# Last pair of graphs: graph 1's gather from halves, a norm moved behind the second combination, the last kept state in halves

## The chip, the cores and the metric

One core of a Trainium2 chip. The time is the device time of one execution in microseconds (us); the kernel before was timed in 3 runs. TensorE (PE in the profile, PEld for its weight loads), VectorE (DVE), ScalarE (ACT), GpSimd (POOL) and SyncE (SP, which issues the DMAs) each run their own instruction list in order and wait for each other on semaphores.

## The reference, cut to what matters

16 graphs of 512 nodes with 128 features, and two layers with a residual and a layer norm each. Everything is float32.

```python
# layer 0
x = _layernorm(x + relu((d * (adj + I) * d) @ x @ W.T + b))
# layer 1
x_conv = relu(bn2(conv17(relu(bn1(conv1(x))))) + x)      # along the nodes
s   = x @ w_se.T + b_se                                  # 3 columns
A   = exp(-|s_n - s_m|^2) * mask
msg = relu(x @ w_msg.T + b_msg)
x_nmp = A @ msg                                          # the gather
gi = concat(x_conv, x_nmp) @ w_ih.T + b_ih;  gh = x @ w_hh.T + b_hh
r, z = sigmoid(gi_r + gh_r), sigmoid(gi_z + gh_z)
n = tanh(gi_n + r * gh_n)
x = _layernorm(x + (1 - z) * n + z * x)
```

The mask is the adjacency array, which lies in adjT once its diagonal is restored: the exponentials are multiplied by it. "Kept state" is the part of the result that is a factor times x, (3 + tanh) / 2 * x, with the tanh of the z gate.

## The kernel before, in words

The 16 graphs run as 8 pairs (0 to 7). Slot s of a pair is "graph 0" or "graph 1". A Python loop (pair_loop, L262) unrolls the body of each engine eight times; the order of every engine's work is written out by hand in its body, and each step waits on counted semaphores. The first layer of pair p+1 runs inside pair p, so the last pair (7) has only its own second layer, and the second norm and store of pair 6.

Precision: most products are made from halves. A float32 operand is split into a high part (rounded to FP32R by ScalarE) and a low part (the rest, by VectorE), and split3 (L353) makes three matmuls of them, L355 to L357. A plain float32 matmul stands in the profile as two records.

The steps of the last pair that matter here, by engine:

- PE (body at L582): conv2 in five parts (L355 to L357), with the distances between them (L485). Then gather(7, 0) and gather(7, 1), plain float32 (L492), 4 blocks of 128x512 each. In pairs 1 to 6 graph 1 is gathered from halves (gather_halves, L495), in pairs 0 and 7 it is not. Then the gates of graph 0 and graph 1: R, Z and the two parts of N. The first of them, gate R of graph 0 (gate, L507), waits for the out norm of graph 0 of pair 6 (its bank still holds that result), and for both halves of graph 0's convolution (xch, xcl) and of its gather (nmh, nml). At the end kept_end (L559) and state_y1_end (L567) add the transposed kept state and new state of graph 1 into two banks, two blocks of 128 to a bank.
- ACT (body at L825): exps (L796), message_out (L753), conv2_out (xch, L803), gather_out (nmh, L808), out_norm (L785, recorded at L662), then the gates' tanh. mask_hi (L755) makes the high half of the masked exponentials of graph 1 into the tiles x1h and x1l of the other parity, in two operations of 128x1024.
- DVE (body at L1194): combine_near and combine_far (L1086), mask (L1065), second_norm (L1148, recorded at L930 to L937) of graph 0 and graph 1 of pair 6, combine_mixed in two halves (L1107, L1109), xc_lo (xcl, L1115), nm_lo (nml, L1120), then the gates' elementwise work. message_lo (L1076) and mask_lo (L1071, two operations) make the low halves for gather_halves; mask_lo writes over the convolution's signals, so it waits for the fifth part of conv2, and for mask_hi. Behind the last pair: state_end (L1192) in two halves of 256 columns, then the statistics of the end.
- POOL (body at L1407): second_rsqrt (a power, L1358, and a product, L1372) after each second norm, and state_kept (L1405), the factor times x. After the last pair it makes the kept state of graph 1 in one operation of 128x512, and then the two second_rsqrt of pair 7.

ScalarE's conv2_out reads what combine_mixed leaves, so it waits for both of its halves.

Of the kernel before, what the change touches and what calls it, by code (L numbers as in the profile page):

```python
# [61 lines left out]
def after(pair, slot):  # L62

    return pair * 2 + (slot + 1)
# [12 lines left out]
def gnn_kernel(nc, t, out):  # L77
    ctx = ExitStack()
    with ctx:
# [106 lines left out]
        def bank(i):  # L186
# [34 lines left out]

        r_mm, z_mm, hn_mm, in_mm, tr_ok, tz_ok, tr1_ok, q1_ok, q2_ok, n_ok, factor_ok, kept_ok, minus_ok, y1_ok, y1_mm = (
            sem(x) for x in "r_mm z_mm hn_mm in_mm tr_ok tz_ok tr1_ok q1_ok q2_ok n_ok factor_ok kept_ok minus_ok y1_ok y1_mm".split())
        end_hn, end_in, end_q1, end_q2, end_n, end_minus, end_y1_mm, end_out_first, end_out_second, ident_ok = (
            sem(x) for x in "end_hn end_in end_q1 end_q2 end_n end_minus end_y1_mm end_out_first end_out_second ident_ok".split())
        mv1_ok, var1_ok, minus_mean1_ok, rstd1_ok, shift1_ok, out_ok = (sem(x) for x in "mv1_ok var1_ok minus_mean1_ok rstd1_ok shift1_ok out_ok".split())


# [123 lines left out]
        def _(pe):  # L352
# [203 lines left out]
                    mm = nc.tensor.transpose(bank(END_FIRST_BANK)[:, b * P:(b + 1) * P], y1[0][:, b * P:(b + 1) * P], ident)  # L556
                mm.then_inc(y1_mm, 1)

            def kept_end():  # L559

                pe.wait_ge(kept_ok, after(PAIRS - 1, 1))
                pe.wait_ge(ident_ok, 1)
                for b in range(NB):
                    o = bank(END_Y1_BANK[b // 2])[:, b % 2 * P:(b % 2 + 1) * P]
                    nc.tensor.matmul(o, kept[1][:, b * P:(b + 1) * P], ident, start=b % 2 == 0, stop=False)

# [15 lines left out]
            def body(pair, par, first=False, last=False):  # L582
                conv2(pair, 0, first)
                dist_rows(pair, first)
                if not first:
                    transpose_y1(pair - 1, 0)
                conv2(pair, 1, first)
                distance(pair, 0)
                conv2(pair, 2, first)
                distance(pair, 1)  # L590
                if not first:
                    transpose_y1(pair - 1, 1)
                conv2(pair, 3, first)
                conv2(pair, 4, first)
                pe.wait_ge(exp_ok, after(pair, 1))
                gather(pair, 0)
                if not last:
                    aggregate(pair + 1, 0)
                    aggregate(pair + 1, 1)
                    aggregate_through(pair + 1, 0)  # L600
                if first or last:
                    gather(pair, 1)
                else:
                    gather_halves(pair, par)
                if not last:
                    aggregate_through(pair + 1, 1)
                if first:
                    pe.wait_ge(w_hi, GATE_WEIGHTS)
                    pe.wait_ge(w_lo, GATE_WEIGHTS)
                gate(pair, par, 0, GATE_R, first)  # L610
                gate_n_hidden(pair, par, 0, first)
                gate(pair, par, 0, GATE_Z, first, None, None if last else lambda: transpose_x1(pair + 1, 0))
                gate_n_input(pair, 0)
                if not last:
                    conv1(pair + 1, 1 - par, 0, False)
                    messages(pair + 1, 1 - par, 0)
                    transpose_x1(pair + 1, 1)
                gate(pair, par, 1, GATE_R, first)
                if not last:
                    conv1(pair + 1, 1 - par, 1, False)  # L620
                    messages(pair + 1, 1 - par, 1)
                gate(pair, par, 1, GATE_Z, first, transpose_y1_first if last else None)
                if last:
                    gates_n_end(par, 0)
                    gates_n_end(par, 1)
                else:
                    gate_n_hidden(pair, par, 1, first)
                    gate_n_input(pair, 1)
# [20 lines left out]
            messages(0, 0, 1)  # L649
            tap_sum("B3", 1)  # L650
            pair_loop(body)
            kept_end()
            state_y1_end(0)
            state_y1_end(1)


        @block.scalar
        def _(act):
# [166 lines left out]
            def body(pair, par, first=False, last=False):  # L825
# [14 lines left out]
                    exps(pair, 0, False)  # L840
                exps(pair, 1, first)
                message_out(pair, 0, False)
                message_out(pair, 1, not first and not last)
                if not last:
                    degree(pair + 1, 1)
                if not first and not last:
                    mask_hi(pair, par)
                if first:
                    act.wait_ge(staged_in, 16)
# [73 lines left out]
        def _(dve):  # L923
# [270 lines left out]
            def body(pair, par, first=False, last=False):  # L1194
# [15 lines left out]
                if not first:  # L1210
                    second_norm(pair - 1, 0)
                mask(pair, 1)
                if not first:
                    second_norm(pair - 1, 1)
                if not first and not last:
                    scale_in(pair + 1, 0)
# [1 line left out]
                if first:  # L1218
                    weights_lo(CONV2_WEIGHTS, GATE_WEIGHTS)
                elif not last:  # L1220
                    scale_in(pair + 1, 1)
                combine_mixed(pair, 1)
                if first:
                    scale_in(1, 1)
                elif not last:
# [128 lines left out]
        def _(pool):  # L1354
# [47 lines left out]
            def state_kept(pair, s, par):  # L1402

                pool.wait_ge(factor_ok, after(pair, s))
                nc.gpsimd.tensor_tensor(kept[s], kept_factor[s], x1T[par][s], ALU.mult).then_inc(kept_ok, 1)  # L1405

            def body(pair, par, first=False, last=False):  # L1407
                if not first:
                    state_kept(pair - 1, 1, 1 - par)
# [38 lines left out]
            near_signals(0, 0, True)  # L1448
            near_signals(0, 1, True)
            pair_loop(body)  # L1450
            state_kept(PAIRS - 1, 1, 1)
            for s in range(2):
                second_rsqrt(PAIRS - 1, s)

# [26 lines left out]
```

## Time and profile before

| | |
|---|---|
| median of 3 runs | 430.81 us (430.11 to 431.27) |
| the profiled execution | 430.9 us, of which the span from first to last instruction is 429.1 us |
| mean granted TensorE clock | 0.996 |
| PE busy | 413.9 us, 96% of the span |
| DVE busy | 368.7 us, 86% |
| ACT busy | 276.3 us, 64% |
| POOL busy | 144.3 us, 34% |

The gates, the gathers and the convolution run on PE almost without a gap. A busy share of 96% on PE says that it is the bound on average; what happens at one place is read from the order in time around it. In all rows times are from the start of the span.

### The profile page before, as it was taken

The numbers are of one execution on the slowest core, as the hardware profiler recorded it, in microseconds if no ns is written. First come the engines' busy times: TensorE is split into PE (matmuls) and PEld (weight loads), VectorE is DVE, ScalarE is ACT, GpSimd is POOL, SyncE is SP. The second block draws the span as 40 slices with busy tenths as digits, with TensorE's granted clock in tenths as the row PEclk, the third lists the DMA queues.
The fourth block names the chain that finished last, engine by engine and source line by source line (L and its number), as shares of the span: only waits on it lengthen the run. The fifth ranks groups of instructions, "written<-read, shape, count | busy, mean of one in ns | idle before, by whom it ended". The sixth has DMA issues, their size and how long they took to land.

```text
span 429.1 us, 7122 instructions
## 1 busy us (share of the span) xinstructions
PE 413.9 (96%) x2357; PEld 328.3 (77%) x2357; DVE 368.7 (86%) x912; ACT 276.3 (64%) x550; POOL 144.3 (34%) x160
## 2 busy tenths in 40 slices
PE   7979989999999999999999999999999999999993
PEld 5848837898588967899488976899588985889673
DVE  2488987899989999799988999799988999899745
ACT  3268753876666865868566756868658766765434
POOL 1270141425242181414332270423624252521213
PEclk9999999999999999999999999999999999999998
DMA  8950444107250356207360264405361172100011
GB/s 288 360 187 2 173 146 124 50 9 266 88 155 27 106 189 173 73 1 211 116 190 24 86 210 109 137 2 191 120 182 49 9 282 67 36 2 2 1 50 49
DMA packets 42789, 48.71 MB, mean 114 GB/s; under 512 B 1664, under 2 KB 25856, under 8 KB 42624
## 3 DMA queue, kind: packets, MB, share of 16 engines
q1 hardware_dynamic: 42752, 48.25, 34.8%
q8 instruction: 19, 0.31, 0.3%
q14 instruction: 18, 0.15, 0.1%
HBM read 44.05 MB, written 4.19 MB: 112 GB/s over the span
## 4 chain that ended last, share of the span: by engine, by line
PE 85%; DMA 6%; DVE 3%; ACT 3%; POOL 1%; SPq 1%; issue 1%; ACTq 0%; POOLq 0%; DVEq 0%
PE ps L355 18%; PE ps L356 18%; PE ps L357 18%; PE ps L384 10%; PE ps L492 7%; PE ps L432 3%; PE ps L390 3%; DMA em<-in_w2T 3%; DMA mixed<-in_adjN 2%; PE ps L579 2%; PE ps L412 2%; PE ps L485 1%; PE ps L442 1%; DMA adjT<-in_adjT 1%; ACT w2h L688 1%; DVE em L1065 1%
## 5 line engine op out<-in xcount | busy, mean ns | idle before, releaser
L355 PE MATMUL ps<-sig_h,w2h 128*128 128x256 f32 x320 | 92.8, 290 | 0.8 <-issue 0.8
L1358 POOL TENSOR_TENSOR rstd<-rstd,neg_half 128x4 f32<-128x4 f32 x32 | 48.8, 1526 | 132.9 <-DVE rstd L936 131.0
L356 PE MATMUL ps<-sig_l,w2h 128*128 128x256 f32 x320 | 90.8, 284 | 0.0
L357 PE MATMUL ps<-sig_h,w2l 128*128 128x256 f32 x320 | 90.7, 283 | 0.0
L355 PEld LDWEIGHTS ps<-sig_h,w2h 128*128 128x128 f32 x320 | 60.7, 190 | 4.3 <-issue 2.8
L356 PEld LDWEIGHTS ps<-sig_l,w2h 128*128 128x128 f32 x320 | 60.4, 189 | 0.3
L357 PEld LDWEIGHTS ps<-sig_h,w2l 128*128 128x128 f32 x320 | 60.4, 189 | 0.0
L384 PE MATMUL ps<-adjT,yd 128*128 128x512 f32 x112 | 49.6, 594 | 2.1 <-POOL adjT L1366 2.1
L1405 POOL TENSOR_TENSOR gate_tiles<-gate_tiles,x1T 128x512 f32<-128x512 f32 x16 | 23.9, 1491 | 60.1 <-DVE gate_tiles L1139 55.0
L384 PEld LDWEIGHTS ps<-adjT,yd 128*128 128x128 f32 x112 | 21.1, 190 | 29.6 <-issue 25.6
L796 ACT ACTIVATE em<-ps 128x2048 f32<-128x2048 f32 x16 | 30.0, 1876 | 16.3 <-PE ps L485 13.3
L803 ACT ACTIVATE xch<-gc 128x512 fp32r<-128x512 f32 x16 | 17.0, 1111 | 36.5 <-DVE gc L1109 36.5
L1065 DVE TENSOR_TENSOR em<-em,adjT 128x2048 f32<-128x2048 f32 x16 | 36.6, 2290 | 2.1 <-ACT em L796 1.9
L683 ACT ACTIVATE adjN<-adjN 128x513 f32<-128x513 f32 x60 | 37.0, 620 | 0.7 <-DMA adjN<-in_adjN 0.7
L662 ACT ACTIVATE xN<-xN,shift,rstd 128x128 f32<-128x128 f32 x62 | 25.6, 483 | 18.2 <-POOL shift L1372 18.2
L492 PE MATMUL ps<-em,msg 128*128 128x512 f32 x80 | 35.8, 592 | 0.0
L1358 POOL TENSOR_TENSOR dinv<-deg,neg_half 128x4 f32<-128x4 f32 x16 | 17.2, 1077 | 45.9 <-ACT adjN L683 41.5
L492 PEld LDWEIGHTS ps<-em,msg 128*128 128x128 f32 x80 | 14.5, 189 | 14.9 <-issue 14.9
L956 DVE SCALAR_TENSOR_TENSOR yd<-ps,dinv,b_rep 128x128 f32<-128x128 f32 x64 | 18.0, 343 | 6.2 <-PE ps L390 4.3
L662 ACT ACTIVATE mixed<-ps,shift,rstd 128x128 f32<-128x128 f32 x60 | 22.4, 466 | 1.1 <-POOL shift L1372 1.1
L1366 POOL TENSOR_TENSOR adjT<-adjT,first_weights 128x512 f32<-128x512 f32 x14 | 20.0, 1426 | 9.3 <-DMA adjT<-in_adjT 9.2
L978 DVE TENSOR_TENSOR x1l<-x1T,x1h 128x512 fp32r<-128x512 f32 x16 | 11.6, 728 | 11.4 <-ACT x1h L703 11.4
(184 smaller groups left out, 1052.3 us busy)
## 6 DMA issues: line engine op xcount, KB each, us to landing
adjT<-in_adjT SPq DMA_DIRECT2D x15, 1024.0 KB, 5.3
adjN<-in_adjN SPq DMA_DIRECT2D x14, 1024.0 KB, 5.9
adjT<-in_adjT SPq DMA_DIRECT2D x18, 256.0 KB, 3.9
xN<-in_xN SPq DMA_DIRECT2D x16, 256.0 KB, 2.8
out<-mixed SPq DMA_DIRECT2D x15, 256.0 KB, 2.4
em<-in_w2T SPq DMA_DIRECT2D x1, 1088.0 KB, 11.0
adjN<-in_adjN SPq DMA_DIRECT2D x2, 512.0 KB, 3.9
gate_tiles<-in_staged SPq DMA_DIRECT2D x1, 576.0 KB, 10.1
```

Source lines behind the costliest of these rows:

```text
L355: nc.tensor.matmul(o, wh, parts[0], start=start, stop=False)
L356: nc.tensor.matmul(o, wh, parts[1], start=False, stop=False)
L357: return nc.tensor.matmul(o, wl, parts[0], start=False, stop=stop)
L384: mm = nc.tensor.matmul(bank(ADJ_BANK[s]), yd[s][:, mb, :], adjT[s][:, mb, :], start=mb == 0, stop=mb == NB - 1)
L492: mm = nc.tensor.matmul(bank(GATHER_BANK[s]), msg[:, s, b, 0:D], em[s][:, b, :], start=b == 0, stop=b == NB - 1)
L662: i = nc.scalar.activation(out_[:, b, :], src[:, b, :], ACT.Identity, bias=sh[:, b:b + 1], scale=rs[:, b:b + 1])
L683: i = nc.scalar.activation(adjN[:, b, :], adjN[:, b, :], ACT.Copy, accum_out=deg[s][:, b:b + 1])
L796: nc.scalar.activation(em[s].rearrange("p a b -> p (a b)"), ps[:, 4:8, :].rearrange("p a b -> p (a b)"), ACT.Exp, scale=2.0).then_inc(exp_ ...
L1065: nc.vector.tensor_tensor(em[s], em[s], adjT[s][:], ALU.mult).then_inc(em_ok, 1)
L1358: nc.gpsimd.tensor_tensor(out_, src, neg_half[:, 0:out_.shape[1]], ALU.pow).then_inc(done, 1)
L1366: nc.gpsimd.tensor_tensor(self_loops[s], self_loops[s], ident.unsqueeze(1).to_broadcast([P, NB, P]), ALU.add).then_inc(loops_ok, 1)
L1405: nc.gpsimd.tensor_tensor(kept[s], kept_factor[s], x1T[par][s], ALU.mult).then_inc(kept_ok, 1)
```

## The change

Five edits, all of them for the last pair or for what comes behind it.

1. PE: graph 1 of the last pair is gathered by gather_halves (12 matmuls in place of 8 records).
2. ACT: in the last pair message_out of graph 1 writes the high half (msg_h), and mask_hi runs.
3. DVE, last pair: message_lo comes right behind mask(1), where second_norm(6, 1) stood; mask_lo comes between the two halves of combine_mixed; second_norm(6, 1) comes behind the second half.
4. POOL: the kept state of graph 1 of pair 7 is made in two operations of 128x256, each with a signal on a new semaphore end_kept.
5. PE: kept_end is called once for each half, in the order kept_end(0), state_y1_end(0), kept_end(1), state_y1_end(1).

```diff
-            def kept_end():
-                pe.wait_ge(kept_ok, after(PAIRS - 1, 1))
+            def kept_end(half):
+                pe.wait_ge(end_kept, half + 1)
                 pe.wait_ge(ident_ok, 1)
-                for b in range(NB):
+                for b in range(2 * half, 2 * half + 2):
...
-                if first or last:
+                if first:
                     gather(pair, 1)
                 else:
                     gather_halves(pair, par)
...
-            kept_end()
+            kept_end(0)
             state_y1_end(0)
+            kept_end(1)
             state_y1_end(1)
...
-                message_out(pair, 1, not first and not last)
+                message_out(pair, 1, not first)
...
-                if not first and not last:
+                if not first:
                     mask_hi(pair, par)
...
                 mask(pair, 1)
-                if not first:
+                if last:
+                    message_lo(pair)
+                elif not first:
                     second_norm(pair - 1, 1)
...
+                if last:
+                    mask_lo(pair, par)
                 combine_mixed(pair, 1)
+                if last:
+                    second_norm(pair - 1, 1)
...
+            def state_kept_end(half):
+                pool.wait_ge(factor_ok, after(PAIRS - 1, 1))
+                h = slice(half * HALF, (half + 1) * HALF)
+                nc.gpsimd.tensor_tensor(kept[1][:, h], kept_factor[1][:, h], x1T[1][1][:, h], ALU.mult).then_inc(end_kept, 1)
...
-            state_kept(PAIRS - 1, 1, 1)
+            state_kept_end(0)
+            state_kept_end(1)
```

## Rows read from the trace of the kernel before

**Rows 1.** Page, part 4: the chain that ended last, by engine.
```profile
PE 85%; DMA 6%; DVE 3%; ACT 3%; POOL 1%; SPq 1%; issue 1%; ACTq 0%; POOLq 0%; DVEq 0%
```
**Rows 2.** Chain in order of time (start us, us, what): both gathers of pair 7.
```profile
400.32 6.87 PE ps L492 x16
```
**Rows 3.** Timeline, DVE, 396 to 407 us (start, duration, engine, line, operation).
```profile
396.44 2.29 DVE L1065 TENSOR_TENSOR em<-em,adjT 128x2048 f32<-128x2048 f32 x1 [0.21 <-issue]
398.65 0.88 DVE L930 BATCH_NORM_STATS2 stats<-ps 128x6 f32<-128x128 f32 x4
...
400.17 0.74 DVE L1107 SCALAR_TENSOR_TENSOR gc<-ps,bn_fac,gc 128x512 f32<-128x512 f32 x1
...
401.56 0.74 DVE L1107 SCALAR_TENSOR_TENSOR gc<-ps,bn_fac,gc 128x512 f32<-128x512 f32 x1
...
404.19 2.05 DVE L1115 SCALAR_TENSOR_TENSOR xcl<-gc,xch 128x512 fp32r<-128x512 f32 x2 [1.16 <-ACT xch L803]
406.16 0.67 DVE L1120 TENSOR_TENSOR nml<-ps,nmh 128x512 fp32r<-128x512 f32 x1
```
**Rows 4.** Timeline, ACT, 403 to 409 us.
```profile
403.06 2.09 ACT L803 ACTIVATE xch<-gc 128x512 fp32r<-128x512 f32 x2 [6.46 <-DVE gc L1109]
...
405.53 2.89 ACT L662 ACTIVATE mixed<-ps,shift,rstd 128x128 f32<-128x128 f32 x8
```
**Rows 5.** Timeline, PEld: the first weight load of gate R of graph 0.
```profile
407.08 0.19 PEld L355 LDWEIGHTS ps<-x1h,whhh 128*128 128x128 f32 x1 [0.72 <-ACT mixed L662]
```
**Rows 6.** Chain, pair 6: first matmul of gather_halves, and the work behind its twelve.
```profile
362.26 0.24 PE ps L355
...
365.07 0.89 PE ps L390 x8
```
**Rows 7.** Timeline, pair 6, ACT then DVE: mask_hi, message_lo, mask_lo and what follows.
```profile
349.70 1.05 ACT L760 ACTIVATE x1h<-em 128x1024 fp32r<-128x1024 f32 x1
...
356.84 0.68 DVE L1076 SCALAR_TENSOR_TENSOR msg_l<-msg,msg_h 128x512 fp32r<-128x512 f32 x1
357.44 1.21 DVE L1071 TENSOR_TENSOR sig_h<-em,x1h 128x1024 fp32r<-128x1024 f32 x1
...
359.71 2.01 DVE L1115 SCALAR_TENSOR_TENSOR xcl<-gc,xch 128x512 fp32r<-128x512 f32 x2
```
**Rows 8.** Timeline, pair 1, 106 to 111 us: DVE, then POOL beside it.
```profile
106.06 1.14 DVE L1109 TENSOR_TENSOR gc<-gc,gate_tiles 128x512 f32<-128x512 f32 x1
107.13 0.68 DVE L947 TENSOR_TENSOR yd<-xN,dinv 128x512 f32<-128x512 f32 x1
...
109.11 1.77 DVE L1076 SCALAR_TENSOR_TENSOR msg_l<-msg,msg_h 128x512 fp32r<-128x512 f32 x1
...
106.62 1.46 POOL L1358 TENSOR_TENSOR rstd<-rstd,neg_half 128x4 f32<-128x4 f32 x1
...
108.71 1.62 POOL L1366 TENSOR_TENSOR adjT<-adjT,first_weights 128x512 f32<-128x512 f32 x1 [0.28 <-DMA adjT<-in_adjT]
```
**Rows 9.** Timeline, all engines, 419 to 424 us: the end.
```profile
419.88 1.28 POOL L1405 TENSOR_TENSOR gate_tiles<-gate_tiles,x1T 128x512 f32<-128x512 f32 x1 [5.10 <-ACT gate_tiles L765]
...
420.99 0.45 DVE L1192 SCALAR_TENSOR_TENSOR gate_tiles<-gate_tiles 128x256 f32<-128x256 f32 x1
...
421.21 1.16 PE L565 MATMUL ps<-first_weights,gate_tiles 128*128 128x128 f32 x8 [0.68 <-POOL gate_tiles L1405]
...
422.21 1.06 PE L571 MATMUL ps<-minus_half_ident,gate_tiles 128*128 128x128 f32 x8
...
422.86 0.94 DVE L1160 BATCH_NORM_STATS2 stats<-ps 128x6 f32<-128x128 f32 x4 [0.78 <-PE ps L571]
```
**Rows 10.** Tile near: its operations on POOL (duration ns min/median/max).
```profile
L1389 POOL TENSOR_TENSOR near<-hP x16: 421/573/819, 30.7 to 378.6; 128x132 f32<-128x132 f32 x16
```
**Rows 11.** Windows (stretch, PE, PEld, DVE, ACT, POOL busy, PEclk, DMA share, GB/s).
```profile
8.00:10.00 2.00, 0.59 (x6) 0.40 (x4) 0.67 (x1) 0.14 (x2) 1.01 (x1) 1.00 1.00 346
...
424.00:426.00 2.00, 0.00 (x0) 0.00 (x0) 0.92 (x8) 0.28 (x2) 1.21 (x2) 0.93 0.38 122
```

More of the change, by code:

```diff
@@ L223, in gnn_kernel @@
             sem(x) for x in "r_mm z_mm hn_mm in_mm tr_ok tz_ok tr1_ok q1_ok q2_ok n_ok factor_ok kept_ok minus_ok y1_ok y1_mm".split())
-        end_hn, end_in, end_q1, end_q2, end_n, end_minus, end_y1_mm, end_out_first, end_out_second, ident_ok = (
-            sem(x) for x in "end_hn end_in end_q1 end_q2 end_n end_minus end_y1_mm end_out_first end_out_second ident_ok".split())
+        end_kept, end_hn, end_in, end_q1, end_q2, end_n, end_minus, end_y1_mm, end_out_first, end_out_second, ident_ok = (
+            sem(x) for x in "end_kept end_hn end_in end_q1 end_q2 end_n end_minus end_y1_mm end_out_first end_out_second ident_ok".split())
         mv1_ok, var1_ok, minus_mean1_ok, rstd1_ok, shift1_ok, out_ok = (sem(x) for x in "mv1_ok var1_ok minus_mean1_ok rstd1_ok shift1_ok out_ok".split())
```

## Prediction

> **What bounds the kernel now.** I read the chain that ended last first: 85% of it is PE [rows 1], so time is only won by less PE work, by a stall less, or in the tail behind the last gate. Then the chain in order of time over the last pair. Both gathers of pair 7 are one piece of 6.87 us from 400.32 on [rows 2], so 3.43 us each, ending at 407.19; behind them PE runs the gates. Third, I read who releases the first of those gates. Its weight load stands at 407.08 and the profile puts it down to ACT, the out norm of graph 0 of pair 6 [rows 5]. So the gate starts in the same tenth of a microsecond in which the gather lets it, and the slack of its other inputs decides this change. Those are, on DVE, xc_lo twice and nm_lo of graph 0, which ends at 406.16 + 0.67 = 406.83 [rows 3], and on ACT the out norms, eight blocks from 405.53 in 2.89 us, four of them by 406.98 [rows 4]. The slack is 0.25 us on DVE and nearly none on ACT. That is the place to watch: the change puts work on DVE ahead of this gate.
>
> Last, I read the tail across the engines [rows 9]: the factor on ACT, the kept state on POOL, its transposes, the new state's transposes, statistics, norm, store.
>
> **The change, part by part.** The sum is made against the profiled execution, 430.9 us with a span of 429.1; what lies around the span (1.8 us) is left as it is. The median of the runs shown is 430.81, so the two are alike.
>
> PE, gather of graph 1. In pair 6 the twelve matmuls from halves take from 362.26 to 365.07 = 2.81 us [rows 6], against 3.43 us in float32 [rows 2]. That is 0.62 us less PE work, and the gather ends at 400.32 + 3.43 + 2.81 = 406.56. It starts at 403.75 and needs the low halves by then. The 0.62 us are worth something only if the gate behind them can start at once.
>
> DVE, the queue ahead of the gate. Slots below are start to start, taken from pair 6 or from pair 7 itself.
> - mask(1) ends at 396.44 + 2.29 = 398.73; the next operation starts at 398.65 [rows 3].
> - message_lo takes a slot of 357.44 - 356.84 = 0.60 us [rows 7], to 399.25.
> - The first half of combine_mixed takes 401.56 - 400.17 = 1.39 us [rows 3], to 400.64.
> - mask_lo waits for mask_hi. ACT starts that at 398.76, and two operations of 1.05 us [rows 7] end at about 400.85. ACT is otherwise empty there: it sits idle 6.46 us ahead of xch [rows 4]. The wait costs DVE about 0.25 us; who is queued behind it is the second half of combine_mixed, and behind that all that is said next. mask_lo also waits for the last part of the convolution, which ends as the gather starts, at 400.32: no cost.
> - mask_lo: both operations take 359.71 - 357.44 = 2.27 us [rows 7], from 400.9 to 403.15. That is 0.6 us ahead of the 403.75 at which PE wants it, so the gather itself isn't held.
> - The second half of combine_mixed, 1.39 us, to 404.54. It ended its slot at 401.56 + 1.39 = 402.95 before. So ACT's xch comes 1.6 us later than 403.06 [rows 4], at 404.65.
> - second_norm(6, 1), now behind it: 400.17 - 398.65 = 1.52 us [rows 3], to 406.06. By then xch of graph 0 is there (404.65 + half of 2.09 = 405.7), so the idle 1.16 us in front of xc_lo [rows 3] is used up: the cover that hid part of the added work is gone.
> - xc_lo twice, 406.16 - 404.19 = 1.97 us, to 408.03; nm_lo 0.67 us, to 408.70.
>
> ACT, the other path to the same gate. Everything from xch on is 1.6 us late: the out norm of graph 0 starts at 407.1 and its four blocks (half of 2.89 us, [rows 4]) end at 408.55. So the two paths arrive within 0.15 us of each other, DVE's last.
>
> Sum at the gate: it can start at 408.70 + 0.05 = 408.75 where it started at 407.08 [rows 5], **1.67 us later**, after PE has sat idle from 406.56 for 2.2 us. The saved 0.62 us of PE work only lengthen this idle time. With the slots a little shorter or longer I take 1.5 to 1.9.
>
> Behind the gate nothing new comes last. The out norm of graph 1 of pair 6 needs second_rsqrt on POOL, whose power wants to start at 406.1 and finds xc_lo running. In pair 1 such a power was drawn out to 1.46 us until DVE's L1109 was over at 107.20 and ended 0.88 us later, while the next DVE operation on two SBUF tiles (L947, at 107.13) kept its 0.68 us [rows 8]. By that pattern the power ends at 407.05 + 0.9 = 407.95 and the shift at 408.2, ahead of ACT's 408.55; the second out norm ends at 410.0, gather_out of graph 1 at 410.5, its nm_lo at 411.2. The second gate (R's nine matmuls take 2.1 us, so from 410.85 on) needs the out norm of 410.0, and graph 1's gates come later still. All of the gates move by the same 1.67 us.
>
> Tail. Kept state in halves on POOL: the trace has no operation of 256 columns. It has 512 columns in 1.28 us [rows 9] and 132 columns in 0.42 us at least and 0.57 in the median [rows 10]; on a line between them 256 columns take 0.70, or 0.80 by the median. In times of before, the first half is there at 420.6, the second at 421.3 (421.5), where the whole was there at 421.16. The first half lets PE start its transposes 0.6 us earlier. What counts now is the new state's first half, state_end(0) on DVE. It reads two SBUF tiles and starts at 420.99 for 0.45 us [rows 9], now in the middle of POOL's second half. In pair 1 a DVE operation on two SBUF tiles that met a POOL operation of 512 columns ended only after it: message_lo took 1.77 us from 109.11, to 110.88, with POOL's own ending at 110.33 [rows 8]. Before, state_end(0) ended 0.28 us after POOL's 421.16. So now it ends at 421.28 + 0.27 = 421.55. From there PE has twelve records to do (state_y1_end(0), kept_end(1), state_y1_end(1)). The eight of L571 last 1.06 us and the records come every (422.21 - 421.21) / 8 = 0.125 us [rows 9], so twelve last 1.56 us: from 421.60 to 423.16, against 422.21 + 1.06 = 423.27 before. The first half's statistics are out of the way earlier, but the last ones wait for this end as before (0.94 us for four from 422.86, of which the last two start just as PE ends). **The tail gives back 0.11 to 0.15 us**; I take 0.15. Without POOL in its way state_end(0) ends at 421.41 and the tail gives 0.3; with the longer POOL halves it costs 0.1. The first second_rsqrt of pair 7 starts 0.15 to 0.3 us later on POOL; the second one's input comes three microseconds later, so it isn't held, nor is the last store.
>
> On the port between DVE and POOL the Trainium skill (SBUF — State Buffer, section "SBUF: two separate sides") says that a DVE operation with two SBUF inputs and a GpSimd operation that reads SBUF hold a shared port pair as an exclusive lock, for the whole of whichever starts first. The trace agrees where POOL's operation is wide (message_lo, above), and speaks against "the whole instruction" for the small power. By the rule to the letter the tail gives as I have it, and the gate would come later; that is rival B.
>
> Sum: +1.67 - 0.15 = +1.5 us, 430.9 + 1.5 = **432.4 us**, 0.35% more.
>
> **The rivals.**
> A. The forecast, +1.5 us, from +1.2 to +2.0 by its own bounds: 432.1 to 432.9.
> B. POOL in front of xc_lo. second_rsqrt's power gets in between the two xc_lo and holds the second back for its 0.9 us (what ran of it behind 107.20 [rows 8]); then nm_lo of graph 0, and so the gate, come 0.9 us later still: +2.4, 433.3 us. For it: message_lo's 1.77 us. Against it: L947, untouched beside the same power [rows 8]. This is what the Trainium skill's lock would do if it is held to the end of the power.
> C. Not slower by more than can be told: the lock doesn't hold state_end(0), which decides the tail. From the point on at which POOL's second half doesn't reach over 421.0, or lets DVE pass, the tail gives 0.3 and, with the gate at the short end of its bound (+1.5), the sum is +1.2: 432.1 us, within 0.3%. For it: DVE already ran beside POOL for 0.17 us at 421.0 at no visible cost. Against it: rows 8.
> D. PE stays the bound. If I have DVE's queue wrong and the inputs are there by 406.56, the gate starts 0.5 us earlier than before and the whole gives -0.5 to -0.7: 430.3 us. It decides from the point at which nm_lo of graph 0 ends before 406.56, 2.1 us before my time for it. For it only that the change moves a norm behind the combination; against it that the norm stays ahead of xc_lo, and that 2.87 us of DVE work have only 1.16 us of idle time to go into.
> E. PE's clock. PE was idle for up to 1.4 us between 8 and 10 us and was granted the full clock [rows 11]; in the stretch 424 to 426, with PE done at 423.27, the mean was 0.93 [rows 11], so it fell to the lower level, 1.2 GHz, before 426. An idle time of 2.2 us lies between. If the clock falls there, the nine matmuls of one gate alone cost 2.1 us more: +3.6 or over, 434.5 us.
>
> **How the numbers follow.** Chances: A 0.60, B 0.14, C 0.13, D 0.06, E 0.07. The predicted time is A's. About 0.3% (1.29 us here) is what a measurement of this kernel can tell from no change, and A's own bounds lie on both sides of it, more above than below: I split it 0.37 slower, 0.23 same. Slower is 0.37 + B 0.14 + E 0.07 = 0.58; same is 0.23 + C 0.13 + half of D 0.03 = 0.39; faster 0.03. A, B and C hold 0.87, so the range spans A's and B's bounds with the scatter of the runs shown (0.5 to 0.7 us either way of the median): 431.4 to 433.6 us. D and E are left out.
>
> **What would show it.** In the profile of the changed kernel: PEld's first weight load of gate R of graph 0 near 408.75, with a wait of about 2 us on DVE nml or ACT's out norm, and the gather's last matmul near 406.56; mask_lo between 400.9 and 403.2 and xc_lo starting at 406.06 with no idle time before it; gathers of 3.43 and 2.81 us. B shows as an xc_lo pair of 2.9 us in place of 1.97, C as a state_end(0) of 0.42 us, D as no wait in front of the gate, E as a PEclk under 1 in the stretch of the gates and matmuls more than 0.234 us apart. The prediction is wrong at its root if the gate doesn't wait; it is wrong in size if second_norm or xc_lo takes another time than here, since each tenth on DVE between 400.9 and 408.7 goes into the end.

## The result and the profile after

| | before | changed |
|---|---|---|
| median | 430.53 us of 6 runs (430.10 to 431.27) | 433.24 us of 6 runs (431.67 to 434.44) |
| profiled execution | 430.9 us, span 429.1 | 433.89 us, span 432.1 |
| ratio | | 1.006 (95% interval 1.0044 to 1.0076) |

Slower by 2.7 us in the medians, where 1.5 us was forecast: the time lies in the range of 431.4 to 433.6, and the way is right, but the amount is almost double. What follows first shows that the 1.5 us are there (1.6 in the profile), and then where the rest is.

The page of the changed kernel, part 1 and the chain by engine:

```profile
PE 414.1 (96%) x2361; PEld 329.5 (76%) x2361; DVE 371.9 (86%) x915; ACT 278.1 (64%) x552; POOL 145.6 (34%) x161
...
PE 78%; DVE 10%; ACT 4%; DMA 3%; issue 2%; SPq 1%; POOL 1%; DVEq 0%; ACTq 0%; POOLq 0%
```

PE still has 96%; only the chain's share of DVE, 10% in place of 3% [rows 1], hints that DVE has got between PE and the end. The average can't show more. The timeline of DVE, ahead of gate R of graph 0 of pair 7, can (start, duration, engine, line, operation; answers to rows 3; the line numbers of the changed file are a few higher):

```profile
397.82 2.29 DVE L1066 TENSOR_TENSOR em<-em,adjT 128x2048 f32<-128x2048 f32 x1 [0.21 <-issue]
400.03 0.69 DVE L1077 SCALAR_TENSOR_TENSOR msg_l<-msg,msg_h 128x512 fp32r<-128x512 f32 x1
400.63 0.74 DVE L1108 SCALAR_TENSOR_TENSOR gc<-ps,bn_fac,gc 128x512 f32<-128x512 f32 x1
401.41 0.69 DVE L1110 TENSOR_TENSOR gc<-gc,gate_tiles 128x512 f32<-128x512 f32 x1
402.18 1.23 DVE L1072 TENSOR_TENSOR sig_h<-em,x1h 128x1024 fp32r<-128x1024 f32 x1
403.32 1.22 DVE L1072 TENSOR_TENSOR sig_h<-em,x1l 128x1024 fp32r<-128x1024 f32 x1
404.46 0.74 DVE L1108 SCALAR_TENSOR_TENSOR gc<-ps,bn_fac,gc 128x512 f32<-128x512 f32 x1
405.24 0.69 DVE L1110 TENSOR_TENSOR gc<-gc,gate_tiles 128x512 f32<-128x512 f32 x1
405.85 0.88 DVE L931 BATCH_NORM_STATS2 stats<-ps 128x6 f32<-128x128 f32 x4
...
407.37 2.02 DVE L1116 SCALAR_TENSOR_TENSOR xcl<-gc,xch 128x512 fp32r<-128x512 f32 x2
409.29 0.70 DVE L1121 TENSOR_TENSOR nml<-ps,nmh 128x512 fp32r<-128x512 f32 x1
```

The second mask starts 1.38 us later than before (396.44 [rows 3]); that is work which nobody changed, and the start of the kernel brings it (below). So everything is read from this mask. From it to the end of nm_lo it is 409.99 - 397.82 = 12.17 us, before 406.83 - 396.44 = 10.39. The idle time of 1.16 us in front of xcl is gone, and behind the mask no operation is marked with one. ACT's timeline (answer to rows 4) has the other path:

```profile
405.97 2.16 ACT L804 ACTIVATE xch<-gc 128x512 fp32r<-128x512 f32 x2 [3.82 <-DVE gc L1110]
408.03 0.58 ACT L809 ACTIVATE nmh<-ps 128x512 fp32r<-128x512 f32 x1
408.51 2.89 ACT L663 ACTIVATE mixed<-ps,shift,rstd 128x128 f32<-128x128 f32 x8
```

and PEld's timeline has the gate's first weight load (answer to rows 5):

```profile
410.10 0.19 PEld L355 LDWEIGHTS ps<-x1h,whhh 128*128 128x128 f32 x1 [2.54 <-ACT mixed L663]
```

12.28 us after the mask, 10.64 before: the gate is 1.64 us later (1.67 forecast), behind a wait of 2.54 us for the load. And from this load to the end of the span it is 432.1 - 410.10 = 22.0 us, as before (429.1 - 407.08 = 22.0): the tail gives nothing that can be seen at this scale. The last DMA issue (L346), whose start is given to a hundredth, comes 19.63 us behind the load and came 19.67 us behind it before. The tail itself, in PE's timeline (answer to rows 9):

```profile
423.67 0.71 PE L565 MATMUL ps<-first_weights,gate_tiles 128*128 128x128 f32 x4
424.64 0.71 PE L571 MATMUL ps<-minus_half_ident,gate_tiles 128*128 128x128 f32 x4 [0.25 <-DVE gate_tiles L1193]
425.19 0.61 PE L565 MATMUL ps<-first_weights,gate_tiles 128*128 128x128 f32 x4
425.63 0.61 PE L571 MATMUL ps<-minus_half_ident,gate_tiles 128*128 128x128 f32 x4
```

The first half's transposes start right behind the gates, but then PE waits for state_end(0), and the last record ends 16.14 us after the gate's load (410.10 to 426.24; before 407.08 to 423.27, 16.19), so 0.05 us are won.

### The profile page after: what moved, and what is told of

Its sections match the earlier page's. It is cut to its first block, busy times and chain, and to the rows that moved or that the text cites. A ratio compares the mean times of both kernels' runs of the same rounds, so it can differ in the third digit from the quotient of the medians.

```text
span 432.1 us, 7139 instructions
## 1 busy us (share of the span) xinstructions
PE 414.1 (96%) x2361; PEld 329.5 (76%) x2361; DVE 371.9 (86%) x915; ACT 278.1 (64%) x552; POOL 145.6 (34%) x161
## 4 chain that ended last, share of the span: by engine, by line
PE 78%; DVE 10%; ACT 4%; DMA 3%; issue 2%; SPq 1%; POOL 1%; DVEq 0%; ACTq 0%; POOLq 0%
PE ps L355 16%; PE ps L356 16%; PE ps L357 16%; PE ps L384 10%; PE ps L492 6%; PE ps L432 3%; PE ps L390 3%; DMA xT<-in_xT 2%; DVE em L1066 2%; PE ps L412 2%; PE ps L579 1%; PE ps L374 1%; DMA adjT<-in_adjT 1%; PE ps L485 1%; PE ps L442 1%
## 5 line engine op out<-in xcount | busy, mean ns | idle before, releaser
L1412 POOL TENSOR_TENSOR gate_tiles<-gate_tiles,x1T 128x512 f32<-128x512 f32 x15 | 22.6, 1505 | 50.1 <-DVE gate_tiles L1140 50.1
L492 PE MATMUL ps<-em,msg 128*128 128x512 f32 x72 | 32.4, 592 | 0.0
L355 PE MATMUL ps<-x1h,whhh 128*128 128x512 f32 (+1 forms) x49 | 20.9, 426 | 2.1 <-ACT mixed L663 2.1
L492 PEld LDWEIGHTS ps<-em,msg 128*128 128x128 f32 x72 | 13.0, 189 | 13.0 <-issue 13.0
```

Of the source, the lines that this page charges most:

```text
L355: nc.tensor.matmul(o, wh, parts[0], start=start, stop=False)
L492: mm = nc.tensor.matmul(bank(GATHER_BANK[s]), msg[:, s, b, 0:D], em[s][:, b, :], start=b == 0, stop=b == NB - 1)
```

## The experiments

Eleven runs, in three groups that shared their runs of the kernel before (medians of before 430.19, 430.48 and 430.53 us). Besides the medians I give two lengths of each profiled execution that leave the start out: from the start of the second mask of pair 7 to the first weight load of gate R of graph 0, and from there to the end of the span. The last column is the change of their sum, 32.66 us before. The span is given to a tenth, so the last two columns hold to 0.05 us. Each ratio is against the kernel before of its own group. head_only and norm_ahead have 6 executions, norm_behind 4, the other experiments 12.

| kernel | median us | ratio (95%) | mask to gate | gate to end | sum |
|---|---|---|---|---|---|
| before | 430.53 | | 10.64 | 22.02 | |
| changed | 433.24 | 1.006 (1.0044 to 1.0076) | 12.28 | 22.00 | +1.62 |
| tail_only | 430.53 | 1.0008 (0.9995 to 1.0021) | 10.63 | 22.02 | -0.01 |
| head_only | 432.39 | 1.0048 (1.0031 to 1.0065) | 12.26 | 21.99 | +1.59 |
| unused_sem | 430.28 | 0.9996 (0.9985 to 1.0007) | 10.65 | 22.03 | +0.02 |
| norm_ahead | 433.24 | 1.0074 (1.0051 to 1.0098) | 13.55 | 23.57 | +4.46 |
| changed, again | 432.10 | 1.0048 (1.0030 to 1.0065) | 12.27 | 22.01 | +1.62 |
| keep_warm | 431.91 | 1.0028 (1.0011 to 1.0044) | 12.36 | 22.05 | +1.75 |
| norm_behind | 435.79 | 1.0125 (1.0106 to 1.0145) | 12.23 | 25.59 | +5.16 |
| gate_in_parts | 429.49 | 0.9970 (0.9956 to 0.9985) | 9.80 | 22.04 | -0.82 |
| parts_no_halves | 430.08 | 0.9990 (0.9974 to 1.0005) | 10.22 | 22.18 | -0.26 |
| one_kept_half | 429.80 | 0.9980 (0.9964 to 0.9996) | 10.65 | 21.86 | -0.15 |
| changed, third time | 433.49 | 1.0052 (1.0033 to 1.0070) | 12.28 | 23.58 | +3.20 |

**The two parts alone.** tail_only is the kernel before with the edits on POOL and on PE's end:

```diff
-            kept_end()
+            kept_end(0)
             state_y1_end(0)
+            kept_end(1)
             state_y1_end(1)
...
-            state_kept(PAIRS - 1, 1, 1)
+            state_kept_end(0)
+            state_kept_end(1)
```

> Only the last kept state in halves, on POOL and in PE's transposes; the gather of pair 7 is as before. Theory (the tail gives almost nothing, as state_end(0) on DVE waits for POOL's second half): from the weight load of gate R of graph 0 in pair 7 to the end of the span 22.0 us as before, so 0 to -0.1 us in the span, if the first 46 us of the span are the same. Rival 1 (halves overlap as meant): -0.3 to -0.5 us. Rival 2 (the changed program itself shifts its start, whatever the edit is, by what the changed kernel showed, 1.4 us in the first 16 us): +1.2 to +1.4 us, with the first mask of pair 0 near 46.8 in place of 45.4.

The sum is as before within its 0.05 us, and the ratio's interval holds 1. Both rivals are out: the halves don't overlap for a gain, and the first mask of pair 0 stood at 45.13, not at 46.8.

head_only is the rest, the gather with what goes with it (the two edits on ACT are in it and left out here):

```diff
-                if first or last:
+                if first:
                     gather(pair, 1)
...
-                if not first:
+                if last:
+                    message_lo(pair)
+                elif not first:
                     second_norm(pair - 1, 1)
...
+                if last:
+                    mask_lo(pair, par)
                 combine_mixed(pair, 1)
+                if last:
+                    second_norm(pair - 1, 1)
```

> Only the gather of graph 1 from halves in pair 7 with the edits on ACT and DVE that go with it; the kept state at the end is whole. Theory: from the start of the second mask of pair 7 to the weight load of gate R of graph 0 12.3 us in place of 10.64, so +1.65 us for the kernel, and what the median of the changed kernel has beyond that (2.7 us in all) is the first 16 us of an execution, when the loads land, and not the edit. Rival (the edit costs the whole 2.7 us): +2.7 us with an unchanged start.

+1.59 us from the mask on; the gate at 12.26. So what the profile shows of the change is in this part, and the mechanism has its size. Its median, 2.2 us above before, is again more than 1.6.

**Is it the start?** In the profiled execution of the changed kernel the 1.38 us were there at the first mask of pair 0 already (46.85 against 45.39), after loads that landed later. A new semaphore is the only thing of the change that reaches that far up.

```diff
-        end_hn, end_in, end_q1, ... = (
+        end_kept, end_hn, end_in, end_q1, ... = (
```

> The kernel before with one more semaphore, named end_kept, that nobody uses: no work added or moved. Theory (the start scatters by how the first loads land, and differs a little from program to program): within 0.2% of before, 429.5 to 431.5 us. Rival (the new semaphore, which moves the numbers of all that are named after it, costs the 1.2 us): +1.2 us, 431.7 us, with the first mask of pair 0 near 46.8.

Nothing: 0.9996, first mask at 44.82. In the thirteen profiled executions this mask stands between 43.75 and 46.85, and for the changed kernel alone at 46.85, 43.75 and 46.01. This is scatter from execution to execution, which the medians average; the 1.4 us of the one profile say nothing on the change.

**Where the norm stands.** norm_ahead leaves the second norm where it was:

```diff
                 mask(pair, 1)
-                if last:
-                    message_lo(pair)
-                elif not first:
+                if not first:
                     second_norm(pair - 1, 1)
+                if last:
+                    message_lo(pair)
...
                 combine_mixed(pair, 1)
-                if last:
-                    second_norm(pair - 1, 1)
```

> As head_only, but the second norm of graph 1 of pair 6 stays where it stood, between the second mask and the low half of the messages. Theory (everything ahead of xch on DVE moves the out norm of graph 0 and the gate with it): low halves of the mask ready at 404.4 in the times of before, so the gather of graph 1 starts 0.7 us late; xch 2.7 us later than before; gate R of graph 0 released by ACT near 409.8, +2.7 us in all. Rival (only the sum of DVE's work counts, wherever the norm stands): as head_only, +1.65 us, or 0.25 us less since the norm fills the wait for the high halves.

The gate comes at 13.55 us, +2.91 against before (2.7 forecast), released by ACT, with DVE idle for 1.20 us in front of xcl again. So it isn't only the sum of DVE's work. But the stretch behind the gate is 1.55 us longer as well, and no theory had that. PE's timeline shows it:

```profile
409.03 0.49 PE L355 MATMUL ps<-x1h,whhh 128*128 128x512 f32 x1 [2.35 <-ACT mixed L662]
409.37 0.59 PE L356 MATMUL ps<-x1l,whhh 128*128 128x512 f32 x1
409.75 0.63 PE L357 MATMUL ps<-x1h,whhl 128*128 128x512 f32 x1
410.18 0.63 PE L355 MATMUL ps<-xch,wihh 128*128 128x512 f32 x1
...
412.74 0.44 PE L355 MATMUL ps<-x1h,whhh 128*128 128x512 f32 x1
413.01 0.40 PE L356 MATMUL ps<-x1l,whhh 128*128 128x512 f32 x1
413.24 0.40 PE L357 MATMUL ps<-x1h,whhl 128*128 128x512 f32 x1
```

and the windows (stretch, busy time of PE, PEld, DVE, ACT, POOL, then PEclk, DMA):

```profile
407.00:409.00 2.00, 0.00 (x0) 0.00 (x0) 1.77 (x3) 2.00 (x7) 0.00 (x0) 1.00 0.00 0
409.00:411.00 2.00, 1.97 (x5) 1.59 (x6) 0.11 (x1) 1.86 (x5) 0.00 (x0) 0.60 0.41 131
411.00:413.00 2.00, 2.00 (x6) 1.57 (x5) 0.58 (x1) 0.02 (x1) 0.00 (x0) 0.55 0.43 131
413.00:415.00 2.00, 2.00 (x10) 1.64 (x9) 0.43 (x1) 0.67 (x1) 0.00 (x0) 1.00 0.03 8
```

Eight matmuls come every 0.43 us in place of 0.23: TensorE's clock went to its lower level, 1.2 GHz, after an idle time of 2.35 us, and came back while the gate ran. That is rival E, at 1.6 us and not at the 2.1 us and more that it was given. In this kernel PE also waits 0.75 us in front of graph 1's gather, for the low halves of the mask (0.7 expected).

**The clock.** The theory now: in the changed kernel too, with its idle time of 2.1 us, the clock falls in a part of the executions. The changed kernel was run again twice, to have more executions with their mean clocks:

> The changed kernel once more. Theory (TensorE's clock falls in the 2 us idle time ahead of gate R of graph 0 in some executions, and costs them about 1.6 us): about half of the executions show a mean granted clock of 0.993 or 0.994, and these are longer by 1 to 2 us on average; where the profiled one is among them, a stretch at half clock stands in the gates of pair 7. Median 432.0 to 433.3 us. Rival (the clock plays no part; the scatter is the start alone): mean clock and time don't go together, and the profile shows the full clock from 26 us to the end of PE's work in every execution.

> The changed kernel a third time, for more executions with their clocks. Theory (the clock falls in some executions in the idle time ahead of gate R): those with a mean clock of 0.994 or less, three to six of twelve, are 1.3 to 2.2 us longer on average than the rest; of the kernel before at most one in ten has such a clock. Rival (scatter of the start alone): no such difference.

With the first set, these are 30 executions: 16 have a mean clock of 0.992 to 0.994 and take 433.6 us on average, 14 have 0.996 to 0.998 and take 431.9 us. In the third set it was eight of twelve, more than expected. The kernel before has such a low mean in 5 of 81 executions. Against the other 76 (430.6 us on average), the 14 take 1.3 us more and the 16 take 3.0 us more.

A low mean doesn't say where the clock fell. The kernel before has no wait of 2 us in front of its gate, and its five low executions are still 1.2 us longer than its others; why isn't shown. In the profile of unused_sem the clock fell between 10 and 16 us (0.50 from 12 to 14), after PE had been idle for 2.11 us. So not each of the 16 has to have lost its time at the gate; that most have rests on how many they are. One is seen directly: the profiled execution of the third set, span 432.9 and mean 0.994. PE's timeline around its gate R, and the windows:

```profile
409.35 0.47 PE L355 MATMUL ps<-x1h,whhh 128*128 128x512 f32 x1 [2.19 <-ACT mixed L663]
...
410.36 0.39 PE L356 MATMUL ps<-xcl,wihh 128*128 128x512 f32 x1
410.59 0.42 PE L357 MATMUL ps<-xch,wihl 128*128 128x512 f32 x1
410.82 0.61 PE L355 MATMUL ps<-nmh,wihh 128*128 128x512 f32 x1
411.23 0.63 PE L356 MATMUL ps<-nml,wihh 128*128 128x512 f32 x1
...
413.79 0.60 PE L356 MATMUL ps<-x1l,whhh 128*128 128x512 f32 x1
414.22 0.41 PE L357 MATMUL ps<-x1h,whhl 128*128 128x512 f32 x1
```

```profile
408.00:410.00 2.00, 0.65 (x3) 0.58 (x4) 1.21 (x2) 2.00 (x7) 0.69 (x2) 1.00 0.00 0
410.00:412.00 2.00, 2.00 (x8) 1.63 (x7) 0.69 (x1) 1.12 (x3) 0.00 (x0) 0.71 0.60 190
412.00:414.00 2.00, 2.00 (x6) 1.53 (x5) 0.43 (x1) 0.69 (x1) 0.00 (x0) 0.50 0.24 72
```

The gate starts at 12.28 us as ever, the fall comes 1.4 us later, and the end is 23.58 us after the gate: 1.58 us more than in the other two profiles of the same kernel. These two agree to 0.03 us from the mask to the last DMA issue.

keep_warm fills the idle time with work that nobody needs:

```diff
                     gather_halves(pair, par)
+                if last:
+                    for _ in range(8):
+                        nc.tensor.matmul(bank(4), whhh[:, 0:P], w2h[:, 0:4, :], start=True, stop=True)
```

> The changed kernel with eight extra matmuls of 128x512 behind the gather from halves in pair 7, into a bank that nobody reads; their result is not used. They fill 1.9 of the 2.1 us in which PE waits. Theory (clock): no execution has a clock of 0.993 that comes from the end, the gate starts as in the changed kernel (12.3 us behind the second mask), and the median falls by 0.5 to 0.9 us against the changed kernel, to 1.4 to 1.7 us above the kernel before. Rival (the clock plays no part): same median as the changed kernel, or longer where the eight matmuls run into the gate.

PE's timeline: the extra work, and the wait that is left of 2.1 us.

```profile
405.91 1.98 PE L607 MATMUL ps<-w2h,whhh 128*128 128x512 f32 x8
408.28 0.47 PE L355 MATMUL ps<-x1h,whhh 128*128 128x512 f32 x1 [0.40 <-DVE nml L1124]
```

The gate is at 12.36, 0.09 later than without. Of twelve executions three have a mean clock of 0.993, but they take 432.0 us, as the others do (431.9). The profiled one is among them, and its stretch behind the gate is whole, 22.05 us; its clock fell between 10 and 16 us (0.50 from 12 to 14), and not in the gates. Where it fell in the other two isn't known. An execution with a low mean and 433.0 us or more, which the changed kernel has in 15 of 30, doesn't occur here in twelve. The median fell by only 0.2 us against the changed kernel of the same group, which had four of the long executions; the mean fell by 0.54, from 432.48 to 431.94. The forecast of 0.5 to 0.9 in the median is a miss, in the mean it holds. What is left over the kernel before is 1.2 us by the ratio, 1.4 by the medians and 1.75 in the profile: the wait itself can't be bought back in this way.

**The norm out of the way.** norm_behind is head_only with the norm further down:

```diff
                 combine_mixed(pair, 1)
-                if last:
-                    second_norm(pair - 1, 1)
...
                 nm_lo(pair, 0)
+                if last:
+                    second_norm(pair - 1, 1)
```

> As head_only, but the second norm of graph 1 of pair 6 comes behind the low part of graph 0's gather, out of DVE's way to gate R. Theory (two paths end at gate R, and ACT's is as late as DVE's): the gate is released by ACT's out norm of graph 0, only 0.1 us earlier than in head_only, 12.15 us behind the second mask; and then the out norm of graph 1, whose norm is now 2 us later, holds the hidden part of gate N of graph 0 for about 2 us. In all 3.5 to 4 us over before, 433.7 to 434.2 us. Rival (the norm in DVE's queue is what costs): the gate comes 1.5 us earlier than in head_only, and the time is that of before or less.

The gate is only 0.03 us earlier than in head_only, though 1.5 us of DVE work went from its path: ACT's out norm is the other path. And the second wait is there, as PEld's timeline shows:

```profile
408.61 0.19 PEld L355 LDWEIGHTS ps<-x1h,whhh 128*128 128x128 f32 x1 [2.48 <-ACT mixed L662]
...
412.83 0.19 PEld L355 LDWEIGHTS ps<-x1h,whhh 128*128 128x128 f32 x1 [2.31 <-ACT mixed L662]
```

The last of gate R's nine matmuls starts at 410.56, so the next could start at 410.8; gate N starts 2.0 us later, with the out norm of graph 1. With the mechanism's 3.6 us it is 5.16 in the profile, since the clock fell here as well (0.56 from 414 to 416 us and 0.59 from 416 to 418, behind the second wait); all four executions of the measurement have a mean clock of 0.991 to 0.993. The median is 5.3 us over before, where 3.5 to 4 was expected; the expectation had left out the clock. The rival is out.

**A version that is faster than both, by 0.3%.** If the late signals are the whole cost, the cure is in their order. gate_in_parts is the changed kernel with ACT's and DVE's work for graph 0 moved into idle time, and with the gate's own parts each behind its own wait:

```diff
+                if g == GATE_R and s == 0 and pair == PAIRS - 1:
+                    split3(bank(g), whhh..., (x1h, x1l), True, False)
+                    pe.wait_ge(nmh_ok, ...); pe.wait_ge(nml_ok, ...)
+                    split3(bank(g), wihh[:, 1]..., (nmh, nml), False, False)
+                    pe.wait_ge(xch_ok, ...); pe.wait_ge(xcl_ok, ...)
+                    split3(bank(g), wihh[:, 0]..., (xch, xcl), False, True).then_inc(r_mm, 1)
+                    return
...
+                if last:
+                    out_norm(pair - 1, 0)
+                    gather_out(pair, 0)
                 conv2_out(pair, 0, first)
...
+                if last:
+                    nm_lo(pair, 0)
                 xc_lo(pair, 0)
```

Gate Z of graph 0 stands ahead of the hidden part of gate N there.

> The changed kernel with three edits in pair 7: ACT makes the out norm of graph 0 of pair 6 and the high part of graph 0's gather ahead of xch, in its idle time; DVE makes the low part of graph 0's gather ahead of xcl; and gate R of graph 0 takes its parts in the order hidden, gather, convolution, each behind its own wait, with the hidden part of gate N behind gate Z. Theory (the signals at gate R are the whole cost of the change, and their order is free): PE goes from the gather at 406.56 (times of before) into the gate without a wait, the gate is done at 408.7 in place of 409.2, and the whole is 0.3 to 0.5 us under the kernel before, 429.7 to 430.3 us. Rival (xch is too late even for the last part, or the out norm of graph 1 holds gate N): the time of before or up to 0.7 us over it.

0.997 (0.9956 to 0.9985), so 0.3% under the kernel before, and -0.82 us from the mask on, more than the 0.3 to 0.5 expected. The highest of its twelve executions is 430.11 us, and only one has a mean clock under 0.995. PE's timeline shows that it goes on from the gather into the gate without a wait:

```profile
406.06 0.40 PE L357 MATMUL ps<-x1l,msg_l 128*128 128x512 f32 x1
406.29 0.39 PE L355 MATMUL ps<-x1h,whhh 128*128 128x512 f32 x1
...
407.46 0.39 PE L357 MATMUL ps<-nmh,wihl 128*128 128x512 f32 x1
407.69 0.42 PE L355 MATMUL ps<-xch,wihh 128*128 128x512 f32 x1
```

Which of the two is the gain, the halves or the order? parts_no_halves has the same edits, but the gather of graph 1 in float32 as before.

> The edits of gate_in_parts without the gather from halves: graph 1 of pair 7 is gathered in float32 as in the kernel before, with no high or low halves made for it; the kept state is in halves. Theory (the 0.6 us less of PE work are what gate_in_parts turned into time, and the order of the gate's parts alone gives little, as the gate was only 0.05 us late before): 0.1 to 0.2 us under the kernel before from the second mask of pair 7 to the end, so 32.5 us where before has 32.66 and gate_in_parts 31.84. Rival (the order of the gate's parts and of the norms is the whole gain): 31.8 to 31.9 us, and the time of gate_in_parts.

-0.26 us against -0.82: the order gives 0.26 (0.1 to 0.2 forecast), and the halves 0.56 of the 0.62 us that they take off PE, once nothing waits for what they cost DVE. The medians are 0.6 us apart as well, but parts_no_halves alone can't be told from the kernel before (the interval holds 1).

**The lock in the tail.** one_kept_half is tail_only without state_kept_end(1), the first half's signal counting for both; it leaves out the product for the second half of the kept state.

> tail_only with POOL's second operation on the kept state left out: the second half of graph 1's kept state of pair 7 stays the bare factor. Theory (POOL's second half holds DVE's state_end(0) back): state_end(0) starts as before and ends after 0.42 us, so its block on PE (L571) starts 0.2 us earlier against the first mask than in tail_only, and the end comes 0.15 to 0.3 us earlier. Rival (state_end(0) takes its time anyway): no change against tail_only.

DVE's state_end(0), in its timeline, and POOL's one half with the power behind it:

```profile
419.85 0.42 DVE L1193 SCALAR_TENSOR_TENSOR gate_tiles<-gate_tiles 128x256 f32<-128x256 f32 x1
...
418.81 0.74 POOL L1411 TENSOR_TENSOR gate_tiles<-gate_tiles,x1T 128x256 f32<-128x256 f32 x1 [5.16 <-ACT gate_tiles L766]
419.50 1.01 POOL L1359 TENSOR_TENSOR rstd<-rstd,neg_half 128x4 f32<-128x4 f32 x1
```

and in tail_only, by the line's summary (duration ns min/median/max), and POOL's two halves:

```profile
L1193 DVE SCALAR_TENSOR_TENSOR gate_tiles<-gate_tiles x2: 425/507/589, 420.7 to 421.3; 128x256 f32<-128x256 f32 x2
...
419.58 1.42 POOL L1411 TENSOR_TENSOR gate_tiles<-gate_tiles,x1T 128x256 f32<-128x256 f32 x2 [5.09 <-ACT gate_tiles L766]
```

It starts 24.56 us behind the mask in the one and 24.54 in the other, and takes 0.42 us alone and 0.59 beside POOL's second half. That delay of 0.17 us comes out at the end as about 0.15 us (the sum 32.51 against 32.65; 0.17 at the last DMA issue). So the second half does hold it back, at the low end of what was expected. The small power in its place doesn't: state_end(0) keeps its 0.42 us inside the power's 1.01. The median lies 0.7 us under before, which is more than these 0.15; where the rest comes from isn't shown.

## Why the prediction was right, and where it was not

**What bounds the kernel, and the place to watch:** right. The gate's inputs decided, the two paths arrived together (nm_lo ends at 409.99, the fourth block of the out norm, half of 2.89 us behind 408.51, at about 410.0, the load stands at 410.10). The forecast had DVE last by 0.15 us; the profile names ACT for the wait, and both end in the same 0.05 us.

**PE's gather from halves:** the saving is right, 0.56 us where gate_in_parts and parts_no_halves compare it, for 0.62. The margin in front of it was wrong. mask_lo's second operation ended at 403.32 + 1.22 = 404.54, and PEld took the gather's first weights at 404.60: 0.06 us, and not the 0.6 us worked out. I had compared with the time at which PE's first matmul would start, and the weight load that waits for the signal stands about half a microsecond ahead of that. It cost nothing here; norm_ahead, which had these halves 1.35 us later (403.55 against the mask at 395.48), made PE wait for them, 0.75 us.

**DVE's queue:** right in every slot, to 0.1 us. From the mask, mask_lo started at 4.36 us (4.46 forecast), the second combination at 6.64 (6.71), the norm at 8.03 (8.10), xcl at 9.55 (9.62), nml ended at 12.17 (12.26). The gate came 1.64 us later; 1.67 was the term. The next input, the shift of graph 1's norm on POOL, came 11.78 us behind the mask (11.8 by the forecast's 408.2), and no gate behind the first waited.

**The tail:** the mechanism holds, its size is off. The term was -0.15; against the gate, PE's last record came 0.05 us earlier and the last DMA issue 0.04. POOL's halves cost 0.70 us each, as drawn from the line, and state_end(0) was held 0.17 us; but behind the wait PE's twelve records took 1.60 us, not 1.56, and the statistics came in two pieces, each waiting for PE.

On the port between DVE and POOL, the Trainium skill (SBUF — State Buffer, "SBUF: two separate sides") says that whichever starts first gets the shared pair for its whole instruction, and the other blocks. state_end(0) beside POOL's second half agrees in its direction: in tail_only it took 0.59 us in place of 0.42 and ended 0.28 us after POOL. That the power would hold DVE to its end, rival B, wasn't seen: xcl's two operations took 2.02 us (2.05 before; 2.9 by the rival), though the power ran beside them and was itself drawn out to 1.79 us, and in one_kept_half state_end(0) kept its 0.42 us although the power had started first. Where the page and these times differ, the times decide.

**What was missed is rival E**, the clock, which the sum of A has at nothing. It was given a chance of 0.07 and a price of 3.6 us or over in all. The low mean clock stands in 16 of 30 executions. The chance rested on one sentence, that an idle time of 2.2 us lies between one that kept the full clock and one that lost it; this gives no reason for 0.07 rather than for even odds. The price was taken as one gate's nine matmuls, 2.1 us on top of 1.5; the runs show 1.6 us on top of 1.6, +3.2. A alone would give 432.0 us with a kernel before of 430.5. Four of the six executions of the first set have the low mean clock, and the two in the middle, whose mean is the median of 433.2, are among them. That is the likeliest account of the rest, but with six executions and a start that differs by up to 3 us it isn't a sharp one: of the two others, one took 433.9 us, with 1.4 us from its start. That the time still fell into the range is in part luck, since the range was made for B and for the scatter, and E was left out of it.

**The sum was made against one execution.** That this execution's own start, which differs by up to 3 us, drops out of the comparison was taken for granted; the profiled execution after showed 1.4 us from the start that were none of the change.

Rival C is out by its own sign: state_end(0) took 0.59 us and not 0.42, and the ratio's interval starts at 1.0044. Rival D is out because the gate waited, 2.5 us.

## What to carry to other kernels

Less work on the engine that bounds is worth something only if the next instruction of that engine can start: before moving work to others, list all semaphores that instruction waits for and the slack of each. Here the slack was 0.25 and 0.1 us, and the halves cost DVE 2.87 us ahead of the gate. Where a wait opens on PE, count its clock too: a wait of 2.1 us cost another 1.6, by the mean clocks in about every second execution. And if a product is a sum of parts, wait for each part's inputs ahead of that part: the same halves that cost 1.6 us here give 0.56 in that order.

## What the runs showed of the hardware that was not expected

- TensorE's clock fell to its lower level after PE had been idle for 1.9 to 2.4 us, in some executions and not in others of the same kernel with the same idle time. Three profiles show it in the gates (the changed kernel the third time, norm_ahead and norm_behind); by the low mean clock it is 16 of 30 executions, 2 of 6 in norm_ahead, and 4 of 4 in norm_behind with two such waits. It fell up to 1.4 us after the work had started again. In the first two, eight matmuls of 128x512 came every 0.42 us in place of 0.23, some 1.6 us in all.
- Near 10 us PE waits for DVE, for 0.86 to 2.11 us in the thirteen profiles. The clock fell behind this wait in the two with 2.11 us (unused_sem and keep_warm) and not in the one with 1.98 (the changed kernel the third time). Their first mask stands at 44.82 us in both, not later than in most, so nothing was lost by it that can be seen.
- So a low mean clock is not always lost time: in keep_warm three executions with 0.993 took as long as the rest.
- The first 46 us differ by up to 3 us between executions of one kernel, with the DMA engines nearly full of loads in its first half; from the second mask of the last pair on, two profiles of the same kernel agree to 0.03 us, unless the clock falls. A difference of a microsecond is better read there than from a median.
